# Adding a unit's old output rows in the next unit of a mixture-of-experts stage

## The edit

`put` of a unit's two tiles no longer stands between the weight splits at the end of the unit. The splits follow one another, and `put` of the unit before is made in the next unit, the first tile's behind gate column 2 and the second tile's behind gate column 4 (counted from 0). The last unit's two stand behind the loop. GpSimd's, ScalarE's and TensorE's programs stay as they are.

```diff
+    PUT_AT = (2, 4)
...
                             rest_h(n, f - 1)
                         for v, j in at_f.get(f, []):
                             split_lo(v, j)
+                        if n and f in PUT_AT:
+                            put(n - 1, PUT_AT.index(f))
                     rest_h(n, FT - 1)
                     if n + 1 < UNITS:
                         turn(n + 1)
-                    for v, j in after[:len(after) // 2]:
+                    for v, j in after:
                         split_lo(v, j)
-                    put(n, 0)
-                    for v, j in after[len(after) // 2:]:
-                        split_lo(v, j)
-                    put(n, 1)
...
                 for n in range(UNITS):
                     unit(n)
+                for t in range(UT):
+                    put(UNITS - 1, t)
```

## What the kernel has to compute

```python
x = x + _L0_attn_ref(_layernorm(x), W_qkv, W_out)
...
for k in range(TOP_K):                       # TOP_K = 2
    ...
    gate = silu(einsum('ecd,efd->ecf', disp, wi_gate))   # E = 8, D = 256, F = 1024
    up = einsum('ecd,efd->ecf', disp, wi_up)
    expert_out = einsum('ecf,edf->ecd', gate * up, wo)
    tok_out = expert_out[eid, pos_c]
    out = out + where(valid, ew * tok_out, 0.0)
return x + out
```

## Where the time went without the edit

| | |
|---|---|
| median of 3 runs | 3468.22 us (3461.42 to 3486.38) |
| the profiled execution's own time | 3469.32 us |
| its span | 3467.6 us |
| TensorE matmul, busy | 3120.3 us (90%) |
| VectorE, busy | 2632.9 us (76%) |
| ScalarE, busy | 2271.4 us (66%) |
| GpSimd, busy | 829.7 us (24%) |
| `put` (L1343), 142 of them: busy, mean, idle before | 68.2 us, 480 ns, 352.0 us |
| scatter (L1258), 142 of them: busy, mean, idle before | 146.5 us, 1031 ns, 639.2 us |
| a unit's three weight loads, 1024 KB each, median from issue to landing | 5.0, 7.8 and 12.9 us |

### Profiler output for the unedited kernel

The page is one execution under the profiler, slowest core; times in us unless marked ns, Lnnn a source line. Parts: engine busy times, 40 slices in busy tenths (PEclk is TensorE's granted clock), DMA queues, the critical chain, the costliest instruction groups (busy, mean ns, idle before and its releaser), DMA issues. The chain is left out here.

```text
span 3467.6 us, 65876 instructions
## 1 busy us (share of the span) xinstructions
PE 3120.3 (90%) x23334; PEld 2100.3 (61%) x23334; DVE 2632.9 (76%) x4622; ACT 2271.4 (66%) x5009; POOL 829.7 (24%) x930
## 2 busy tenths in 40 slices
PE   6966999999999999999998557999999999999998
PEld 4443434343444343434442247999999999999998
DVE  5426888888888888888884596777767776767675
ACT  2321877787777877777777355666666665656564
POOL 0011111111111111111111003444444444434343
PEclk9985999999999999999999658999999999999999
DMA  7762011111101111111000505555555555555552
GB/s 255 226 211 70 29 50 50 50 50 50 42 30 32 50 50 50 50 50 44 29 30 1 211 21 213 201 211 209 200 218 192 220 190 216 195 214 192 218 191 85
DMA packets 113534, 424.59 MB, mean 122 GB/s; under 512 B 29814, under 2 KB 31872, under 8 KB 82496
## 3 DMA queue, kind: packets, MB, share of 16 engines
q1 hardware_dynamic: 87648, 367.14, 29.6%
q0 software_dynamic: 24992, 52.29, 4.9%
q10 hardware_dynamic: 576, 1.05, 0.1%
HBM read 337.20 MB, written 85.79 MB: 122 GB/s over the span
## 5 line engine op out<-in xcount | busy, mean ns | idle before, releaser
L601 ACT ACTIVATE probs<-scores 128x512 f32<-128x512 f32 (+3 forms) x2560 | 1227.0, 532 | 424.4 <-PE scores L746 374.9
L617 DVE TENSOR_REDUCE maxima<-fill 128x2 f32<-128x1024 f32 x768 | 908.8, 1220 | 102.8 <-PE fill L699 96.8
L1397 PE MATMUL gu<-x_hi,w_hi 128*128 128x256 f32 x2272 | 647.9, 285 | 32.6 <-DVE X L1351 31.1
L746 PE MATMUL scores<-Q,K 50*128 50x512 f32 (+3 forms) x2560 | 597.6, 463 | 73.3 <-ACT probs L601 52.4
L1397 PE MATMUL gu<-x_lo,w_hi 128*128 128x256 f32 x2272 | 645.4, 284 | 0.0
L1397 PE MATMUL gu<-x_hi,w_lo 128*128 128x256 f32 x2272 | 645.2, 284 | 0.0
L746 PEld LDWEIGHTS scores<-Q,K 50*128 50x128 f32 x2560 | 243.9, 186 | 647.4 <-ACT probs L601 612.9
L762 PE MATMUL acc<-probs,V 128*32 128x512 f32 (+3 forms) x5120 | 605.8, 553 | 0.4 <-POOL probs L562 0.4
L1326 DVE TENSOR_TENSOR w_lo<-X,w_hi 128x512 fp32r<-128x512 f32 x852 | 567.7, 681 | 2.1 <-ACT w_hi L1284 1.2
L1284 ACT CAST w_hi<-X 128x512 fp32r<-128x512 f32 x852 | 503.7, 617 | 5.7 <-PEq L874 5.7
L1397 PEld LDWEIGHTS gu<-x_hi,w_hi 128*128 128x128 f32 x2272 | 438.5, 193 | 37.8 <-DVE w_lo L1326 33.2
(11 more groups left out here) (198 smaller groups left out, 3991.1 us busy)
## 6 DMA issues: line engine op xcount, KB each, us to landing
X<-wi_gate_in SPq DMA_DIRECT2D x71, 1024.0 KB, 5.0
X<-wi_up_in SPq DMA_DIRECT2D x71, 1024.0 KB, 7.8
X<-wo_in SPq DMA_DIRECT2D x71, 1024.0 KB, 12.9
qparts<-parts SPq DMA_DIRECT2D x128, 128.0 KB, 2.2
kparts<-parts SPq DMA_DIRECT2D x128, 128.0 KB, 2.3
vstore<-vst SPq DMA_DIRECT2D x16, 1024.0 KB, 4.3
Q<-qparts SPq DMA_DIRECT2D x128, 128.0 KB
K<-kparts SPq DMA_DIRECT2D x128, 128.0 KB
```

Of the source, the lines that this page charges most:

```text
L601: nc.scalar.activation(probs[:, s % NP, h, c0:CH], scores[:, bank(s * QH + h, par, SB, NS * QH), c0:CH], ACT.Exp, scale=SCALE).then_inc(pr ...
L617: last = nc.vector.tensor_reduce(maxima[:, g, :, hp, t4, part], both, AXX, ALU.max)
L746: last = mm(scores[:, bank(n + a, par, SB, NS * QH), c0:CH], K[r0:r0 + KROWS, par, kt // 4, hp, kt % 4 * P:(kt % 4 + 1) * P], Q[r0:r0 + KR ...
L1397: last = mm(gu[:, f % GU_BUFS, a], w[sw][:, n % 2, a, k, f * P:(f + 1) * P], x[sx][:, k], start=(a == 0 and j == 0), stop=(j == len(todo) ...
```

## A guess before measuring

The bound was a loop over GpSimd and VectorE, 18.71 us a unit, not quite TensorE. Adding 1.34 us over about 68 units gave 91 us, plus some 10 us for old-row loads: 3570 us, range 3500 to 3630.

## On the chip

The kernel now needs 2.0% more time.

The changed kernel takes 3542.11 us (median of 4 runs, 3529.43 to 3556.1), the kernel before 3473.2 us (4 runs). The ratio is 1.0198, 95% interval 1.0141 to 1.0255: about 69 us slower. The profiled execution of the changed kernel took 3556.1 us, with a span of 3554.4 us. Of the two profiled executions, the experts' stage (from its first gate multiplication to the end) took 1433.7 us in the changed kernel and 1370.9 us in the kernel before, 62.8 us less. The other 24 us between these two executions lie ahead of the stage, where the programs are the same.

A forecast was written before the change was run, and what follows sets the result against it.

The forecast's parts named there:

- the longer way between the two adds: Experts' stage, VectorE: adds start about 2.94 us apart instead of 1.60, lengthening the loop by 1.34 us a unit.
- the wait would only move: Experts' stage: the wait of some 4.7 us leaves its place ahead of the first gate column and falls inside the gate columns.
- where TensorE would stall: At the gate columns, because there are only four column buffers; no separate size given.
- The term of GpSimd: First scatter's start to end of the last old-row load's issue: 10.12 us in the loop, with no growth forecast.
- The term of the landing: Old-row loads' last issue to first add, 5.59 us; some 10 us more in all, falling among weight loads.
- the sum of +1.34 us a unit: Experts' stage loop: 18.71 us becomes 20.05 us, over about 68 units that waited, 91 us.
- The strongest counter-case: Old rows landing under about 3.4 us put the loop below TensorE's work, giving 3410 us; faster by over 1%: 0.14.
- TensorE's own work: Experts' stage: 17.9 us a unit, the level below which the loop must fall for TensorE's idle 4.4% to come back.

## Review

### Why the prediction was right, and which of its terms were not

The prediction was 3570 us, with a range of 3500 to 3630, and slower by over 1%. Measured were 3542.1 us, 69 us or 1.98% (1.41 to 2.55%) over the kernel before.

**The main cause, the longer way between the two adds, was named and holds.** Every unit of the experts' stage closes a loop: the second add releases GpSimd's scatter, then come the gathers of tokens and of old rows, and the next unit's first add waits for these rows. The change puts two gate columns between the adds, so that they start 2.94 us apart instead of 1.60, as forecast to the hundredth. With both adds put behind the same column the kernel took 3468.2 us, no slower than before (ratio 0.9992, 0.9971 to 1.0013). With four columns between them it took 3818.3 us. Taking the two columns out again thus removes the whole measured loss, though it also brings the adds closer together (0.40 us) than they were before the change.

**That the wait would only move was right; where TensorE would stall was not.** The first add still waits for old rows, now between gate columns, 161 us in 64 units. The prediction had TensorE stall at the gate columns, since there are only four column buffers. There it waited 8 us in all, less than the 27 us before the change. Its wait came later, at the output, for the hidden values' low parts from a VectorE that was behind: 80 us instead of 26. Only with four columns between the adds did TensorE stall at the gate columns, 195 us in 51 waits.

**The term of GpSimd was missing.** The prediction left GpSimd's issuing, from the start of a unit's first scatter to the end of its last gather of old rows, at the 10.12 us of one unit. It measured 12.50 us as a mean of the units, against 10.53 before, because the change also joined two pairs of weight splits into one run of four at the unit's end, and GpSimd's second gather of tokens falls on it. This gather's duration went from 0.97 to 2.68 us, which is most of the growth, and it ended 0.85 us after VectorE's run of 2.48 us. With the run cut to two splits the gather took 1.47 us and again ended 0.84 us after it. The Trainium skill (SBUF — State Buffer, section "SBUF: two separate sides") says that GpSimd shares one pair of SBUF ports with VectorE, held as an exclusive lock, and that a VectorE operation with two SBUF inputs takes it against a GpSimd operation that reads SBUF. The splits have two SBUF inputs, the gather takes its row numbers from SBUF, and the traces agree with a full block, 2.68 us instead of 0.97, which here lasted over a run of four operations. That this port is the reason was not tested apart.

**The term of the landing had the wrong sign.** The landing is the time from the end of the last gather's issue to the first add. The estimate was that it would cost some 10 us more in all, since the gathers of old rows fall among the weight loads. It got shorter, 3.24 us against 5.59, 2.35 us in each unit. What had been missed is that the landing gives way. The weight loads start 7.39 us after a unit's first add in the changed kernel (12.07 us in the kernel before). The issue of the last gather of old rows ends 9.4 us after that start, when two of the three loads are through; before it was 1.5 us. So less is left to wait for behind the last gather. With a quarter of the weight loads the landing was 1.99 us, with the weight loads held back until the old rows had landed it was 1.91, and in no kernel was its mean under 1.78: about that is its floor here, and what stood above it went when the weight loads were out of its way.

**So the sum of +1.34 us a unit came out as +0.94:** +1.34 for the adds, +1.97 for GpSimd, -2.35 for the landing, -0.01 for the rest. Two errors nearly cancelled, in part by luck and in part because the landing gives way to what GpSimd adds. The forecast, 68 units times 1.34 us and 10 us on top, came to some 101 us, where 69 were measured.

**The strongest counter-case had its condition met and its conclusion failed.** It said that with a landing under 3.4 us the loop would fall below TensorE's own work, 17.9 us a unit (its busy share of 95.6% of a unit of 18.71 us), and the kernel would take 3410 us. The landing did fall to 3.24 us, but by the same shift GpSimd's issuing grew, and the loop stayed above, at 20.07 us. TensorE's own work was estimated well: with a quarter of the weight loads ten units in a row took 17.7 us, and TensorE was busy 177.00 of 177 us.

**Why the pieces don't add up one by one.** Shortening one piece moves the others against the weight loads. Taking 2.54 us out of the adds brought 0.97 us a unit, because the landing went back to 5.00. Taking 1.10 us out of GpSimd's issuing, by moving two of the four splits, brought 0.06, because the landing grew by 1.03. In these two kernels and in the changed one the old rows landed 11.6, 12.5 and 12.6 us after the weight loads' start, and the last of the weights 11.6, 12.1 and 11.9 us after it: in these three, asking for the rows earlier did not bring them before the weights. (In the kernel before, where they are asked for as the loads start, they came 7.1 us after that start, ahead of the last weights.) With the second add two columns later the landing took back only 1.46 of the 2.54 us before it was at its floor, and there the scatter also met the weight loads, which made GpSimd wait another 3.3 us for it on average. With the weight loads held back until the old rows had landed, the changed kernel and the kernel before took nearly the same, 3493.6 and 3488.2 us: GpSimd then waited for the scatter instead, which lay beside the loads. In that order the change costs nearly nothing.

What stays open is by which rule the transfers share the DMA engines. The runs show only that the weight loads lengthen the others and by how much. No order run here brought the unit down to TensorE's own work with all the weights loaded.

### What to carry to other kernels

When one step closes a loop through another engine and a transfer, count the loop from its last release to its next one, and don't put work between the two halves of what releases it: two gate columns between two adds cost 69 us here, and the same deferral with the adds side by side cost nothing, because what it lost on GpSimd it got back on the adds and the landing. Where a transfer of such a loop lies beside bulk loads, shortening another piece may give nothing, since the transfer may land no sooner than the loads do; ask of each wait where its floor is. A term read from one trace holds only while the phase of the engines against each other stays, so after a move look again at what each transfer and each long run of an engine now falls on.

### What the runs showed of the hardware that had not been expected

- A run of VectorE's splits held an indirect DMA's issue on GpSimd until the run was over: 2.68 us with a run of four and 1.47 with a run of two instead of 0.97 to 1.00, ending 0.84 to 0.89 us after the run, whether the issue was of a gather of tokens, of old rows or of a scatter. It depends on when the issue starts: most of those held had started 0.6 to 0.7 us after the run's start, while in the kernel with a quarter of the weight loads eleven gathers that started 0.3 us after it were done in 1.20 us, in the midst of the run. On a single split an issue took 1.27 us at most in the changed kernel.
- Old rows and their weights of slots, 128 rows of 1 KB and 128 single numbers to a tile, landed 1.2 to 1.9 us after the end of their last issue when the weight loads were through (second add behind column 6), and up to 6.9 us after it while 3 MB of weights were loading (kernel before).
- The scatter's landing, which GpSimd doesn't notice as a rule because gathers of tokens cover it, made it wait 3.3 us on average when the scatter started together with the weight loads (second add behind column 6), and 3.8 us when it started about 3 us behind them (kernel before, weight loads held back).
